# The tail of a two-layer graph kernel: earlier degree inverses, self products ahead, a leaky unit made of two products

**Profiler page.** The page is one execution under the profiler, slowest core; times in us unless marked ns, Lnnn a source line. Parts: engine busy times, 40 slices in busy tenths (PEclk is TensorE's granted clock), DMA queues, the critical chain, the costliest instruction groups (busy, mean ns, idle before and its releaser), DMA issues. The chain is left out here.

```text
span 2364.9 us, 43959 instructions
## 1 busy us (share of the span) xinstructions
PE 1545.5 (65%) x8119; PEld 1147.3 (49%) x8119; DVE 1708.9 (72%) x6985; ACT 592.3 (25%) x1718; POOL 1701.0 (72%) x1794
## 2 busy tenths in 40 slices
PE   5566666666666666665776676666666666666675
PEld 4333433343343443343446666655566655566542
DVE  8777777777777777777657776777777777777767
ACT  5222222222222222222462212212221222212213
POOL 6777777777777777776457777777777777777733
PEclk8778888888888888887778888898888899988986
DMA  5333333333333333333034444444444444444421
GB/s 177 91 91 90 92 91 91 92 89 92 91 90 92 92 89 92 91 90 78 28 100 120 118 119 117 119 118 119 118 117 119 118 119 117 117 120 118 116 73 60
DMA packets 214454, 240.60 MB, mean 102 GB/s; under 512 B 97210, under 2 KB 165562, under 8 KB 214426
## 3 DMA queue, kind: packets, MB, share of 16 engines
q0 software_dynamic: 79872, 164.11, 28.0%
q1 hardware_dynamic: 134182, 76.07, 11.8%
q10 hardware_dynamic: 372, 0.12, 0.0%
HBM read 226.85 MB, written 13.26 MB: 102 GB/s over the span
## 5 line engine op out<-in xcount | busy, mean ns | idle before, releaser
L495 POOL DMA_INDIRECT rows<-table,indices x832 | 801.6, 964 | 258.6 <-issue 255.8
L543 POOL DMA_INDIRECT rows<-table,indices x832 | 793.2, 953 | 267.4 <-issue 243.3
L762 PE MATMUL ps<-onehot,msg 128*97 128x128 f32 x1664 | 290.4, 329 | 392.4 <-DVE sum_feat L1018 389.4
L762 PEld LDWEIGHTS ps<-onehot,msg 128*97 128x97 f32 x1664 | 234.4, 197 | 551.4 <-DVE sum_feat L1018 529.8
L668 ACT ACTIVATE ends<-ps,is_end 128x96 f32<-128x96 f32 x832 | 215.6, 342 | 829.8 <-PE ps L846 826.4
L752 PE MATMUL ps<-w_edge,stream 128*128 128x384 f32 x832 | 412.7, 633 | 0.0
L1106 DVE TENSOR_TENSOR_SCAN scanned<-stream,ps 96x512 f32<-96x512 f32 x208 | 252.8, 1215 | 198.3 <-PE ps L838 195.7
L990 DVE TENSOR_TENSOR pre<-rows,ps 128x768 f32<-128x768 f32 x208 | 198.5, 954 | 234.1 <-DMA rows<-table,indices 231.5
L838 PE MATMUL ps<-ident,rows 128*96 128x128 f32 x832 | 147.6, 305 | 278.5 <-DMA rows<-table,indices 277.7
L1085 DVE TENSOR_SCALAR onehot<-columns,dst_rel 128x128 f32<-128x128 f32 x832 | 248.8, 299 | 97.5 <-PE ps L854 91.9
L1009 DVE TENSOR_SCALAR onehot<-columns,dst_rel,gate 128x128 f32<-128x128 f32 x832 | 285.9, 344 | 31.7 <-DVE gate L999 16.3
(11 more groups left out here) (112 smaller groups left out, 1211.1 us busy)
## 6 DMA issues: line engine op xcount, KB each, us to landing
stream<-same_dst SPq DMA_DIRECT2D x208, 192.0 KB
rows<-table,indices POOLq DMA_INDIRECT x1664
stream<-in_edge_attr_t SPq DMA_DIRECT2D x208, 64.0 KB, 2.1
indices<-in_src_lanes SPq DMA_DIRECT2D x416, 2.0 KB, 1.7
table<-rows SPq DMA_DIRECT2D x13, 386.0 KB, 3.4
table<-pre SPq DMA_DIRECT2D x13, 384.0 KB, 2.5
stream<-inv_degree SPq DMA_DIRECT2D x13, 192.0 KB, 2.8
out<-x_nodes SPq DMA_DIRECT2D x13, 192.0 KB, 1.9
```

The lines of the kernel that those rows point to most:

```text
L495: nc.gpsimd.indirect_dma_start(rows[:, slot, j * ROW0:(j + 1) * ROW0], None, table0[:, :], bass.IndirectOffsetOnAxis(ap=indices[:, slot, j ...
L543: nc.gpsimd.indirect_dma_start(rows[:, slot, j * ROW1:(j + 1) * ROW1], None, table1[:, :], bass.IndirectOffsetOnAxis(ap=indices[:, slot, j ...
L762: last = nc.tensor.matmul(ps[0:D + 1, 4 + slot % 2, j * P:(j + 1) * P], msg[:, slot % 2, j, :], onehot[:, slot % 2, j, :], start=True, sto ...
```

**Old kernel.**

| | us |
|---|---|
| median of 3 runs | 2360.56 (2356.93 to 2361.73) |
| span of the profiled execution | 2364.9 |
| VectorE busy | 1708.9 (72%) |
| GpSimd busy | 1701.0 (72%) |
| TensorE busy | 1545.5 (65%) |
| ScalarE busy | 592.3 (25%) |

**Task.**

```python
# h = relu(layernorm(x)); x = x + gated_message_layer(h)      (first layer)
# h = relu(layernorm(x)); x = x + sage_layer(h)               (second layer)
def sage_layer(x, edge_index, W_self1, W_neigh1, W_pool, b_pool, W_self2, W_neigh2, g1, beta1, g2, beta2):
    src, dst = edge_index
    deg = segment_sum(ones(E), dst, N)
    agg_sum = segment_sum(x[src], dst, N)
    h_mean = agg_sum / maximum(deg, 1.0)[:, None]
    out1 = batch_norm(x @ W_self1 + h_mean @ W_neigh1, g1, beta1)      # over all N nodes
    hp = relu(x @ W_pool + b_pool)
    h_max = where(deg[:, None] > 0, segment_max(hp[src], dst, N), 0.0)
    out2 = batch_norm(x @ W_self2 + h_max @ W_neigh2, g2, beta2)
    return leaky_relu(out1 + out2, negative_slope=0.01)
# N = 6250 nodes, E = 106250 edges sorted by dst, 96 features, all float32
```

**Change tried.** The degrees are inverted by VectorE in the last step of the edge loop, ahead of the last maxima instead of behind them. The broadcast loads of inverses run four chunks ahead instead of two. TensorE makes the self product of a chunk three steps before that chunk's other two products, in four buffers, and begins them when the scans and the scaled ends are done; it waits for the last sums and maxima only ahead of the first maxima product. The maxima product has a semaphore of its own. In `finish`, ScalarE makes 0.99 relu(v) of the summed part v, and TensorE adds two products in PSUM, v with 0.01 times the identity and the positive part with the identity; VectorE adds that sum to the residual straight from PSUM. The evacuation by ScalarE, the leaky operation of VectorE and the residual addition of GpSimd are gone.

```diff
@@ -140,6 +141,8 @@
         y_tile = sb("y_tile", [P, 2, 4, D])
         out_rows = rows
         mean_chunk, scaled1, summed_parts = u_chunk, u_chunk, h_chunk
+        columns = sb("columns", [P, P])
+        positive_parts, slope = stream, columns[0:D, 0:D]
         stats = sb("stats", [P, 2, 4, 6])
         mv = sb("mv", [P, 2, 4, 2])
         rstd = sb("rstd", [P, 2, 4])
...
@@ -552,15 +555,6 @@
             nc.gpsimd.tensor_tensor(bn_rstd[:, :], bn_c[:, 0:2], power[0:D, 0:2], ALU.pow).then_inc(norm_rstd, 1)
 
 
-            def finish(step):
-                if (c := step.item(3)):
-                    at, slot, turn = c
-                    wait(pool, finish_leaky, at + 1)
-                    chunk = x_nodes[:, bass.ds(at * 4, 4), :]
-                    nc.gpsimd.tensor_tensor(chunk, chunk, y_tile[:, slot, :, :], ALU.add).then_inc(finish_added, 1)
-            walk_nodes(pool, 3, finish)
-
-
         @block.scalar
         def _(act):
             for to, of in ((w_table0[0:D, 0:D], mW1[0:D, :]), (w_table0[0:D, D:ROW0], gW1[0:D, :]),
...
@@ -675,9 +669,9 @@
                 if (c := step.item(2)):
                     at, slot, turn = c
                     wait(act, out_products, at + 1)
-                    nc.scalar.activation(sum_feat[0:D, bass.ds(at * CHUNK, CHUNK)], ps[0:D, 2 + slot, :], ACT.Copy)\
+                    nc.scalar.activation(sum_feat[0:D, bass.ds(at * CHUNK, CHUNK)], ps[0:D, slot, :], ACT.Copy)\
                       .then_inc(out_kept, 1)
-            walk_nodes(act, 2, outs)
+            walk(act, NCH, 2, RING, 2 * RING, outs)
 
 
             act.wait_ge(norm_coefficients, 6)
...
@@ -688,13 +682,13 @@
                     wait(act, finish_summed, at - 1)
                     nc.scalar.activation(scaled1[0:D, slot, :], sum_feat[0:D, bass.ds(at * CHUNK, CHUNK)],
                                          ACT.Identity, bias=bn_c[:, 2:3], scale=bn_a[:, 0:1]).then_inc(finish_scaled1, 1)
-                if (c := step.item(2)):
-                    at, slot, turn = c
-                    wait(act, finish_turned, at + 1)
-                    wait(act, finish_added, at - 1)
-                    nc.scalar.activation(y_tile[:, slot, :, :].rearrange("p t f -> p (t f)"), ps[:, 6 + slot, 0:4 * D],
-                                         ACT.Copy).then_inc(finish_evac, 1)
-            walk_nodes(act, 2, finish)
+                if (c := step.item(1)):
+                    at, slot, turn = c
+                    wait(act, finish_summed, at + 1)
+                    wait(act, finish_turned, at - 1)
+                    nc.scalar.activation(positive_parts[0:D, slot, :], summed_parts[0:D, slot, :], ACT.Relu,
+                                         scale=1.0 - SLOPE).then_inc(finish_positive, 1)
+            walk_nodes(act, 1, finish)
 
 
         @block.tensor
...
@@ -858,32 +852,42 @@
             walk_edges(pe, 2, edges1)
 
 
-            pe.wait_ge(sums_added, ET)
-            pe.wait_ge(maxima_added, ET)
+            pe.wait_ge(scan_done, NG)
+            pe.wait_ge(ends_done, NG)
             pe.wait_ge(update_kept, NCH)
 
             def outs(step):
-                at, slot, turn = step.item()
-                h = h_feat[0:D, bass.ds(at * CHUNK, CHUNK)]
-                wait(pe, out_kept, at - 1)
-                wait(pe, out2_kept, at - 1)
-                nc.tensor.matmul(ps[0:D, 4 + slot, :], w_neigh[:, 1, :], max_feat[:, bass.ds(at * CHUNK, CHUNK)],
-                                 start=True, stop=True)
-                nc.tensor.matmul(ps[0:D, 2 + slot, :], w_self[:, 0, :], h, start=True, stop=False)
-                wait(pe, out_mean, at + 1)
-                nc.tensor.matmul(ps[0:D, 2 + slot, :], w_neigh[:, 0, :], mean_chunk[0:D, slot, :],
-                                 start=False, stop=True).then_inc(out_products, 1)
-            walk_nodes(pe, 0, outs)
+                if (c := step.item(0)):
+                    at, slot, turn = c
+                    wait(pe, out_kept, at - 3)
+                    nc.tensor.matmul(ps[0:D, slot, :], w_self[:, 0, :], h_feat[0:D, bass.ds(at * CHUNK, CHUNK)],
+                                     start=True, stop=False)
+                if (c := step.item(3)):
+                    at, slot, turn = c
+                    if isinstance(at, int) and at == 0:
+                        pe.wait_ge(sums_added, ET)
+                        pe.wait_ge(maxima_added, ET)
+                    wait(pe, out2_kept, at - 3)
+                    nc.tensor.matmul(ps[0:D, 4 + slot, :], w_neigh[:, 1, :], max_feat[:, bass.ds(at * CHUNK, CHUNK)],
+                                     start=True, stop=True).then_inc(out2_product, 1)
+                    wait(pe, out_mean, at + 1)
+                    nc.tensor.matmul(ps[0:D, slot, :], w_neigh[:, 0, :], mean_chunk[0:D, slot % 2, :],
+                                     start=False, stop=True).then_inc(out_products, 1)
+            walk(pe, NCH, 3, RING, 2 * RING, outs)
 
 
             def finish(step):
                 if (c := step.item(1)):
                     at, slot, turn = c
-                    wait(pe, finish_summed, at + 1)
-                    wait(pe, finish_evac, at - 1)
+                    wait(pe, finish_positive, at + 1)
+                    wait(pe, slope_made, 1)
+                    wait(pe, finish_added, at - 1)
                     for j in range(4):
-                        last = nc.tensor.transpose(ps[:, 6 + slot, j * D:(j + 1) * D],
-                                                   summed_parts[0:D, slot, j * P:(j + 1) * P], ident[0:D, 0:D])
+                        nc.tensor.matmul(ps[:, 6 + slot, j * D:(j + 1) * D], summed_parts[0:D, slot, j * P:(j + 1) * P],
+                                         slope[:, :], start=True, stop=False)
+                        last = nc.tensor.matmul(ps[:, 6 + slot, j * D:(j + 1) * D],
+                                                positive_parts[0:D, slot, j * P:(j + 1) * P], ident[0:D, 0:D],
+                                                start=False, stop=True)
                     last.then_inc(finish_turned, 1)
             walk_nodes(pe, 1, finish)
 
...
@@ -1077,6 +1081,11 @@
                     wait(dve, picked, zero[0] - RING + 1)
                 if one:
                     wait(dve, rows_summed, one[0] + 1)
+                if three and isinstance(three[0], int) and three[0] == NG - 1:
+                    dve.wait_ge(degree_moved, 16)
+                    nc.vector.tensor_scalar(degree[:, :], degree[:, :], 1.0, None, ALU.max).then_inc(degree_inverted, 1)
+                    dve.wait_ge(degree_inverted, 1)
+                    nc.vector.reciprocal(degree[:, :], degree[:, :]).then_inc(degree_inverted, 1)
                 if three:
                     wait(dve, picked, three[0] + 1)
                 for j in range(GROUP):
...
@@ -1107,23 +1116,17 @@
                                                  0.0, ALU.mult, ALU.max).then_inc(scan_done, 1)
             walk_edges(dve, 3, edges1)
 
-
-            dve.wait_ge(degree_moved, 16)
-            nc.vector.tensor_scalar(degree[:, :], degree[:, :], 1.0, None, ALU.max).then_inc(degree_inverted, 1)
-            dve.wait_ge(degree_inverted, 1)
-            nc.vector.reciprocal(degree[:, :], degree[:, :]).then_inc(degree_inverted, 1)
-
             def outs(step):
                 if (c := step.item(0)):
                     at, slot, turn = c
                     wait(dve, inverse_loaded[slot], (turn + 1) * 16)
                     wait(dve, out_products, at - 1)
-                    nc.vector.tensor_tensor(mean_chunk[0:D, slot, :], sum_feat[0:D, bass.ds(at * CHUNK, CHUNK)],
+                    nc.vector.tensor_tensor(mean_chunk[0:D, slot % 2, :], sum_feat[0:D, bass.ds(at * CHUNK, CHUNK)],
                                             stream[0:D, slot, :], ALU.mult).then_inc(out_mean, 1)
                 if (c := step.item(2)):
                     at, slot, turn = c
                     chunk = bass.ds(at * CHUNK, CHUNK)
-                    wait(dve, out_products, at + 1)
+                    wait(dve, out2_product, at + 1)
                     nc.vector.tensor_tensor(max_feat[:, chunk], ps[0:D, 4 + slot, :], self_feat[0:D, chunk], ALU.add)\
                       .then_inc(out2_kept, 1)
                     wait(dve, out_kept, at + 1)
...
@@ -1133,9 +1136,10 @@
                     for k, kept in enumerate((sum_feat, max_feat)):
                         nc.vector.bn_stats(bn_stats[:, k, bass.ds(at, 1), :].rearrange("p a f -> p (a f)"),
                                            kept[0:D, bass.ds(at * CHUNK, width)]).then_inc(out_stats, 1)
-            walk_nodes(dve, 2, outs)
-
-
+            walk(dve, NCH, 2, RING, 2 * RING, outs)
+
+
+            nc.vector.tensor_scalar(slope, ident[0:D, 0:D], SLOPE, None, ALU.mult).then_inc(slope_made, 1)
             dve.wait_ge(out_stats, 2 * NCH)
             for k in range(2):
```

(28 more changed lines are left out.)

**Forecast.** The prediction took TensorE and VectorE together to bound the products, and GpSimd's addition to pace the old finish. Some 4 us less in the products and 2 more in the finish gave 2358.5 us, range 2351 to 2367.

**After the run.** The kernel now needs 0.87% more time.

The changed kernel takes 2379.38 us (2374.97 to 2380.48) against 2358.74 us of the kernel before on the same chip: a ratio of 1.0087, 95% interval 1.0075 to 1.0099, so 20.6 us slower.

A forecast was written before the change was run, and what follows sets the result against it.

The forecast's parts named there:

- The clock would rise by itself after some 6 us of denser work: Finish: granted clock of 0.50 rises after some 6 us, so two chunks take 3.0 us and eleven about 1.85.
- the forecast for the stage, 29 us: Finish: two chunks at 3.0, eleven at about 1.85 and 3 us at the ends, 2 us more than before.
- A pass takes 0.08 us at the full clock and 0.17 at the half: Finish: by the spacing of transposes, sixteen passes a chunk need 1.5 us or 3.0 us of TensorE.
- the strongest way to the other side: Finish: clock stays at the half, 13 chunks of 3.0 us make 42 us, total some 2371 us; slower given 0.16.
- The products would give back some 4 us: Products stage: some 4 us shorter, not the 7 TensorE alone would allow, as VectorE keeps four passes a chunk, about 31 us.
- The inverses come about 1 us earlier: Ahead of the first mean: inverses stored about 1 us earlier, no longer behind the 1.53 us of the last maxima.
- GpSimd's addition goes, and with it its pace: Finish: GpSimd's 1.6 us addition and 0.3 us handover, pacing 13 chunks at about 1.9 us each, disappear.

**Why the prediction was wrong.**

The change made the kernel 0.87% slower (interval 0.75 to 0.99%), 20.6 us, where 2358.5 us, no measurable difference, was forecast. The main cause is the finish, the stage that scales and sums the two parts of each chunk, turns them and adds them to the residual: its sixteen float32 passes for each chunk ran at TensorE's half clock from the first to the last, 0.213 us each, and TensorE, busy 44.7 us in that stage, set its length, 47.7 us instead of 27.1. With TensorE kept busy by unread products between the stages, and nothing else changed, the same finish ran at the full clock and took 29.6 us, and the kernel came to 0.26% over the one before. So 18.1 of the finish's 20.6 us more are the clock.

Counted over the tail, from the move of the degrees to the end, the forecast was 2 us less and the traces show 21.0 us more. Of the 23 us between them the finish makes 18.6 (20.6 more instead of 2), the stages ahead of it 10.8 (6.8 more instead of 4 less), and what follows it takes back 6.5 that were not in the sum.

Step by step:

- *The clock would rise by itself after some 6 us of denser work.* This is the step that failed. The granted clock of the finish was 0.50 throughout (1.2 of 2.4 GHz), though TensorE rested at no point from the first chunk's products to the last's. That the forecast for the stage, 29 us, is near what it takes at the full clock (29.55 us) is chance: it counted two chunks at the half clock and the rest at 1.85 us, and at the full clock a chunk took 2.05. Ten products of 512 columns inside the stage did raise the clock, in the one run that had them, and it held to the end; so the stage isn't tied to 0.50, but the narrow products alone did not raise it. The Trainium skill's page "TensorE: Matmul & The Clock Gate", section "What's actually happening", says that the throttled state is the default and that activity releases it; here activity in the sense of a TensorE that never rests did not, over 44 us, and the measurement decides.
- *A pass takes 0.08 us at the full clock and 0.17 at the half.* Too low. These were spacings of transposes; the products of the same shapes are 0.111 and 0.213 us apart. At the half clock that makes 3.4 us for a chunk instead of 3.0. The half clock throughout had been named as the strongest way to the other side, at 42 us for the stage and 2371 us in all; that is what happened, and with 3.4 us a chunk the same sum makes 47 us for the stage; 47.7 were measured.
- *The products would give back some 4 us.* They lost 8.4 us, 46.4 us instead of 38.0. The diff shows why, and I didn't follow it: a self product three steps ahead needs the buffer that the previous step has just filled, so in a ring of four no slack is left, and ScalarE's copy of 0.59 us stands between two steps. A chunk took 3.50 us with 2.57 us of passes, at a granted clock of 1.00. With the lead cut to two the stage took 36.9 us, 1.1 us less than before the change; with the time up to the first mean that is 2.6 us given back, still not 4.
- *The inverses come about 1 us earlier.* Right: 1.57 us, since the inversion no longer stands behind the last maxima.
- *GpSimd's addition goes, and with it its pace.* It went, but the stage was no shorter for it: even at the full clock it took 29.6 us against 27.1, as TensorE's passes took over. And the sum left out what ends GpSimd's program: a drain of 9.6 us that began with its last addition and kept the end 6.7 us beyond the last store. With GpSimd out of the finish the end follows the last addition by 2.35 us instead of 8.80. When GpSimd, with nothing else to do, was made to wait for the last addition, the gap was 9.03 us again. The executions of that kernel without a profile took 7 to 12 us more than the profiled one, which stays open.

With the lead of two and the clock kept up by unread products, the changed kernel is 0.34% faster than before (0.19 to 0.49%), and its tail is 80.1 us against 86.4: 1.4 us ahead of the first mean, 1.1 from the products and 6.5 from the end, less 2.6 us that the finish still costs more.

Not settled: why the narrow products hold a raised clock but don't raise a low one. They differ from the wide ones in more than their columns: weight loads were busy 44.45 of the 48 us around the narrow passes and 1.94 of 5 us under the wide ones. No run here takes these apart.

**What to carry to other kernels.**

Ask at which clock TensorE enters a short stage before moving work to it. Here, after 8.8 us without a pass while the coefficients were made, it began at the half, and 44.7 us of unbroken narrow passes did not raise it; keeping it busy across that gap saved 18.1 us. Count the ring when something is made ahead: with a lead of three in four buffers each step waited for the release of the buffer that the step just before had filled (3.50 us a chunk), and with a lead of two, one buffer of slack, it did not (2.57 us). And look at what closes each engine's program; here GpSimd's drain of over 9 us cost 6.5 us as long as GpSimd made the last addition, and nothing when it was done early.

**What the hardware showed that was not expected.**

- The granted clock of the finish depended on what TensorE had done before: the same 208 passes ran at 0.50 from entry to end, or at 1.00 from entry to end, and ten wide products between narrow ones turned the one into the other, from 0.54 in one window of 5 us to 1.00 in the next.
- GpSimd's closing drain takes 8.6 to 9.6 us, and it does so also where GpSimd has had nothing to do for over 40 us (8.6 us). This kernel gives that engine its 1664 indirect DMAs; whether they are the reason wasn't tried.
- VectorE's sum of the two parts, a 96x512 operation with three operands, took 962 ns in the mean beside GpSimd's additions and 742 ns without them; with the old finish put back into the changed kernel it took 1004 ns. The two rows of the groups by shape, before and after:

```profile
L1159 DVE SCALAR_TENSOR_TENSOR h_chunk<-max_feat,bn_a,u_chunk 96x512 f32<-96x512 f32 x13 | 12.4, 962 | 2.0 <-ACT u_chunk L689 1.0 <-PE ps L885 0.4 <-issue 0.3
```

```profile
L1164 DVE SCALAR_TENSOR_TENSOR h_chunk<-max_feat,bn_a,u_chunk 96x512 f32<-96x512 f32 x13 | 9.6, 742 | 1.1 <-ACT u_chunk L683 1.0
```

Within the trace of the kernel before, one of these operations that began between two of GpSimd's additions took 0.74 us, and the next, which began under one, 1.27 us:

```profile
2340.57 0.74 DVE L1159 SCALAR_TENSOR_TENSOR h_chunk<-max_feat,bn_a,u_chunk 96x512 f32<-96x512 f32 x1
...
2340.84 3.19 POOL L560 TENSOR_TENSOR x_nodes<-x_nodes,y_tile 128x384 f32 x2 [0.61 <-DVE y_tile L1167]
...
2341.90 1.27 DVE L1159 SCALAR_TENSOR_TENSOR h_chunk<-max_feat,bn_a,u_chunk 96x512 f32<-96x512 f32 x1
```

The Trainium skill's page "SBUF — State Buffer", section "SBUF: two separate sides", has VectorE, in an operation with two inputs in SBUF, and GpSimd share a pair of ports that the one which starts first locks for its whole instruction. These rows agree with it in direction.
